# Sharing the last products of a V job and a K job in a fused attention and feed-forward kernel

## The chip, the cores and the metric

One core of one Trainium2 chip runs the whole program. The metric is the device time of one launch in microseconds. The kernel before takes 3293.26 us (median of three runs, 3292.49 to 3294.58).

## The reference, cut to what matters

Two decoder layers on `x` of 32 batches x 100 rows x 256. Each layer is a cross-attention over 361 context rows of 192 values, and then a feed-forward part (a mixture of eight experts in layer 0, a fake-quantised gated MLP in layer 1). Only the attention is touched by the change:

```
q = heads(layernorm(x) @ Wq)            # 16 heads of 64
k = heads(context @ Wk);  v = heads(context @ Wv)      # context: 361 x 192
attn = softmax(q @ k.T * scale)         # layer 1: where(mask, ., -inf) first, and gamma, beta on the layernorm
x = x + (attn @ v) @ Wo + bo
```

The contraction of K and V is over 192 context values: 128 main ones and a rest of 64.

## The kernel before, in words

`kernel` builds four phases, one after the other: attention of layer 0, experts, attention of layer 1, MLP. `attention_phase` (L63) is used for both attentions. It is a software pipeline over 32 batches; each batch is one call of `body` on each engine. The engines are synchronised by semaphores written out by hand, and each engine executes its own list strictly in the order in which the functions below emit it.

A body has 16 half steps `s`, one per head. On TensorE an even half step `s` does the scores of heads s and s+1 (`scores`), then the products with V of heads s-4 and s-3 (`values`), then one projection job of the next batch. An odd half step does the transposes of the probabilities of heads s-3 and s-2 (`transpose_probs`), then one projection job of the next batch. The projection jobs are, by half step: V0 K0 V1 K1 V2 K2 V3 K3 Q0 K4 Q1 K5 V4 K6 V5 K7 (`JOBS`, L60 and on). Two more jobs go in at fixed half steps: at `XT_STEP` = 5 the transposes of the normalised x of the next batch ("xt"), ahead of K2, and at `O_STEP` = 7 the output projection of the previous batch ("o"), ahead of K3.

All these jobs write to two PSUM banks, `ring_ps`, taken in turn. `slot_number` counts the jobs in their order in the body, so a job waits until the bank of the job before the last has been emptied (`take_slot`, `ring_free`). A V job is emptied by one ScalarE pass (L424). A K or Q job is emptied by ScalarE into the f16 high part (L417, L420), and then by VectorE into the f16 low part (L512, L516); `ring_free` comes with the second. The xt job is emptied by ScalarE (L408 or L405), the output by VectorE (L556).

Because two jobs in a row never have the same bank, and xt stands between V2 and K2, K2 takes the bank of V2. The output between V3 and K3 gives K3 the bank of V3, and Q0 the bank of the output.

The values are split into f16 high and low parts, so a K or V job is five products: for the 128 main values high x high, high x low and low x high, and two for the rest. The rest has 64 values, and all its tiles hold them twice, in partitions 0 to 63 and 64 to 127. `c_stack` holds the high part of the context's rest in partitions 0 to 63 and the low part in 64 to 127. Product 4 is `c_stack` by the high part of the weights' rest, product 5 is `c_stack` by its low part (L657 and L658 for K, L676 and L677 for V). A K product streams 361 columns, a V product 512. Scores are products over 64 rows (one head), head s in array rows 0 to 63 and head s+1 in rows 64 to 127, to two different banks.

ScalarE's order in a body: at even s the exponentials of heads s and s+1 (L436, each followed by a read of its accumulator), then the evacuation of that half step's jobs; at odd s the evacuation of that half step's jobs. After the jobs of half step 2 comes `evac_av` (L442, the high part of the previous batch's attention output, heads 8 to 15), after those of half step 10 the same for heads 0 to 7 of this batch. After the jobs of half step 3 comes `context_hi` (L384, L385), the f16 high parts of the context of batch b+2.

VectorE's order: at even s the row maxima of two heads (`row_max`: L531 in layer 0, L528 twice in layer 1); at odd s two copies of transposed probabilities (L542) and a reciprocal (L536), at half steps 3 and 11 `hidden_lo` (L547), which waits for `evac_av`; then the low parts (L512, L516) or the output sum (L556) of the jobs of the half step before. The low part of K7 stands at the end of the body, so before the next body's first row maximum. Layernorm work of the next batch stands at half steps 0, 1 and (layer 1) 3. GpSimd multiplies the probabilities (L330), scales the context at half step 2, makes its low part (L318) at half step 4 and splits xt at half step 6.

In layer 0 the scores of heads s and s+1 wait for the exponentials of the two heads before (`exp_done`), which read the score banks. In layer 1 they wait only for the row maxima, which copy the scores to `masked`.

Of the kernel before, what the change touches and what calls it, by code (L numbers as in the profile page):

```python
# [24 lines left out]
F16 = mybir.dt.float16  # L25
I32, U32 = mybir.dt.int32, mybir.dt.uint32
ALU = mybir.AluOpType
ACT = mybir.ActivationFunctionType
AX = mybir.AxisListType

P = 128
BATCH, SEQ, DIM = 32, 100, 256
KEYS, CTX = 361, 192
HEADS, HEAD = 16, 64
# [3 lines left out]
LAST_KEYS = KEYS - 2 * P  # L38
# [15 lines left out]

T_LAG, AV_LAG = 2, 4
PT_RING = 4
O_STEP, XT_STEP = 7, 5

LN_STEPS = (0, 1, 2, 3)
K_JOBS, Q_JOBS, V_JOBS = 8, 2, 6  # L60
# [2 lines left out]
def attention_phase(nc, name, x_in, x_out, ctx_main, ctx_rem, wq, wk_main, wk_rem, wv_main, wv_rem, wo,  # L63
# [5 lines left out]
    with ExitStack() as ctx:  # L69
        def sb(label, shape, dt):  # L70
            return ctx.enter_context(nc.sbuf_tensor(f"{name}_{label}", shape, dt))
# [3 lines left out]
        def sem(label):  # L75
            used_semaphores.append(ctx.enter_context(nc.semaphore(f"{name}_{label}")))
            return used_semaphores[-1]
# [7 lines left out]
        wkv_rem_lo = sb("wkv_rem_lo", [P, 2, INNER], F16)  # L85
# [21 lines left out]
        c_rem = sb("c_rem", [P, 2, KEYS], F32)  # L107
        c_hi = sb("c_hi", [P, 2, KEYS], F16)
        c_lo = sb("c_lo", [P, 2, KEYS], F16)
        c_stack = sb("c_stack", [P, 2, KEYS], F16)  # L110
        xt32 = sb("xt32", [P, 2 * SEQ], F32)
        xt_hi, xt_lo = sb("xt_hi", [P, 2 * SEQ], F16), sb("xt_lo", [P, 2 * SEQ], F16)

# [11 lines left out]
        def bank(label):  # L125
            return ctx.enter_context(nc.psum_tensor(f"{name}_{label}", [P, 512], F32))

        score_ps = ctx.enter_context(nc.psum_tensor(f"{name}_score", [P, 2, 512], F32))
        ring_ps = [bank(f"ring{i}") for i in range(2)]
# [13 lines left out]
        xb_ready, c_scaled, c_his, c_los, c_ready = (sem(s) for s in ("xb_ready", "c_scaled", "c_his", "c_los", "c_ready"))  # L143
        xth_ready, xt_ready = sem("xth_ready"), sem("xt_ready")
        ring_full = [sem(f"ring_full{i}") for i in range(2)]
# [9 lines left out]
        JOBS = [job for j in range(K_JOBS) for job in (OTHERS[j], ("k", j))]  # L155
# [3 lines left out]
        def step_slots(s, project, output):  # L159

            out = []
            if output and s == O_STEP:
                out.append(("o", 0))
            if project and s == XT_STEP:
                out.append(("xt", 0))
            if project:
                out.append(JOBS[s])
            return out

        def slot_number(b, slot, kind):  # L170

            if kind == "prologue":
                n = ([("xt", 0)] + JOBS).index(slot)
                return n % 2, n // 2
            base = len(JOBS) + 1
            if kind == "tail":
                n = base + PER_BODY * (BATCH - 1) - 1 + 1
                return n % 2, n // 2
            order = [x for s in range(HEADS) for x in step_slots(s, kind != "last", kind != "first")]
            n = base + order.index(slot)  # L180
            if kind != "first":
                n -= 1
            return n % 2, n // 2 + (PER_BODY // 2) * b
# [5 lines left out]
        def alone(eng, semaphore, value):  # L189


            eng.wait_ge(semaphore, value)
            if not isinstance(value, int):
                carry(eng)
# [32 lines left out]
        with nc.Block() as block:  # L227
# [153 lines left out]
            def _(act):  # L381
                def context_hi(n, par):
                    alone(act, c_scaled, n + 1)
                    nc.scalar.activation(c_hi[:, par, :], c_main[:, par, :], ACT.Copy)  # L384
                    nc.scalar.activation(c_stack[:, par, :], c_rem[:, par, :], ACT.Copy).then_inc(c_his, 1)  # L385

                context_hi(0, 0)

                for k, (src, dst) in enumerate(((0, wq_hi), (1, wkv_hi), (0, wkv_rem_hi))):
# [84 lines left out]
            def _(dve):  # L474
# [83 lines left out]

                def context_stack_lo(n, par):
                    alone(dve, c_his, n + 1)  # L560
                    nc.vector.tensor_tensor(c_stack[HEAD:P, par, :], c_rem[HEAD:P, par, :], c_stack[HEAD:P, par, :],
                                            ALU.subtract).then_inc(c_ready, 1)

                layernorm_stats(0, 0, 0)
# [61 lines left out]
            def _(pe):  # L626
                def take_slot(slot, kind, b):

                    bk, used = slot_number(b, slot, kind)
                    if not (isinstance(used, int) and used == 0):  # L630
                        pe.wait_ge(ring_free[bk], used)
                    return bk
# [6 lines left out]
                                                   ident[0:SEQ, 0:SEQ])  # L639
                    last.then_inc(ring_full[bk], 1)  # L640

                def job(slot, par, kind, n, b):

                    what, j = slot
                    bk = take_slot(slot, kind, b)
                    if slot == JOBS[0]:
                        pe.wait_ge(c_los, n + 1)
                        pe.wait_ge(c_ready, n + 1)
                    if slot == ("q", 0):
                        pe.wait_ge(xt_ready, n + 1)  # L650
                    if what == "k":
                        cols = slice(P * j, P * (j + 1))
                        out = ring_ps[bk][:, 0:KEYS]
                        nc.tensor.matmul(out, wkv_hi[:, 0, cols], c_hi[:, par, :], start=True, stop=False)  # L654
                        nc.tensor.matmul(out, wkv_hi[:, 0, cols], c_lo[:, par, :], start=False, stop=False)
                        nc.tensor.matmul(out, wkv_lo[:, 0, cols], c_hi[:, par, :], start=False, stop=False)
                        nc.tensor.matmul(out, wkv_rem_hi[:, 0, cols], c_stack[:, par, :], start=False, stop=False)  # L657
                        last = nc.tensor.matmul(out, wkv_rem_lo[:, 0, cols], c_stack[:, par, :], start=False, stop=True)  # L658
                    if what == "q":
                        for g in range(4):  # L660
                            out = ring_ps[bk][:, SEQ * g:SEQ * (g + 1)]
                            for t in range(2):
                                w = slice(INNER * t + P * (4 * j + g), INNER * t + P * (4 * j + g + 1))
                                xs = slice(SEQ * t, SEQ * (t + 1))
                                nc.tensor.matmul(out, wq_hi[:, w], xt_hi[:, xs], start=(t == 0), stop=False)  # L665
                                nc.tensor.matmul(out, wq_hi[:, w], xt_lo[:, xs], start=False, stop=False)
                                last = nc.tensor.matmul(out, wq_lo[:, w], xt_hi[:, xs], start=False, stop=(t == 1))
                    if what == "v":
                        t, c = j // 2, j % 2
                        rows = LAST_KEYS if t == 2 else P  # L670
                        keys, cols = slice(P * t, P * t + rows), slice(512 * c, 512 * (c + 1))
                        out = ring_ps[bk][0:rows, :]
                        nc.tensor.matmul(out, c_hi[:, par, keys], wkv_hi[:, 1, cols], start=True, stop=False)  # L673
                        nc.tensor.matmul(out, c_hi[:, par, keys], wkv_lo[:, 1, cols], start=False, stop=False)
                        nc.tensor.matmul(out, c_lo[:, par, keys], wkv_hi[:, 1, cols], start=False, stop=False)
                        nc.tensor.matmul(out, c_stack[:, par, keys], wkv_rem_hi[:, 1, cols], start=False, stop=False)  # L676
                        last = nc.tensor.matmul(out, c_stack[:, par, keys], wkv_rem_lo[:, 1, cols], start=False, stop=True)  # L677
                    last.then_inc(ring_full[bk], 1)

# [68 lines left out]
                def body(b, par, half, kind):  # L748
                    for s in range(HEADS):
                        if s % 2 == 0:  # L750
                            scores(b, par, s)
                            if s >= AV_LAG:
                                values(b, par, s - AV_LAG)
                            elif kind != "first":
                                values(b - 1, 1 - par, HEADS + s - AV_LAG)
                        else:
                            for h in (s - 1 - T_LAG, s - T_LAG):
                                if h >= 0:
                                    transpose_probs(b, h)
                                elif kind != "first":  # L760
                                    transpose_probs(b - 1, HEADS + h)
                        for slot in step_slots(s, kind != "last", kind != "first"):
                            if slot[0] == "xt":
                                transpose_x(kind, b + 1, b)
                            elif slot[0] == "o":
                                output(b - 1, kind, b)
                            else:
                                job(slot, 1 - par, kind, b + 1, b)

                each_batch(pe, body)  # L770
                values(last_b, 1, HEADS - AV_LAG)
# [1269 lines left out]
```

## Time and profile before

| | |
|---|---|
| median of three runs | 3293.26 us |
| the profiled execution's own time | 3291.94 us |
| its span, first to last instruction | 3290.1 us |
| TensorE busy in the span | 2774.9 us (84%) |
| VectorE, ScalarE, GpSimd busy | 1931.1, 1595.4, 1084.7 us |
| mean granted TensorE clock | 0.928 of full |

How to read it: times are microseconds from the start of the span unless marked ns. PE is TensorE's matmuls, PEld its weight loads, DVE VectorE, ACT ScalarE, POOL GpSimd. Matmuls are pipelined, so what one costs is the distance between two starts, not its own duration. A line is `line engine operation out<-in partitions x elements`. The two attentions take about the first 1115 us and the stretch from about 1920 to 3080 us.

### The profile page before, as it was taken

To read this page: it belongs to the slowest core of one execution; us is meant where nothing else is said; L and a number is where in the kernel's file an instruction comes from. 1 tells how busy PE (TensorE), PEld (TensorE's weight loads), DVE (VectorE), ACT (ScalarE), POOL (GpSimd) and SP (SyncE) were. 2 spreads that over 40 slices of the span, in tenths; PEclk is the share of its full clock that TensorE was granted. 3 is DMA by queue.
4 is the path that set the end of the run, shared out by engine and by line. 5 is a ranking of instruction groups with operands and counts; after the bars stand their busy time and mean duration, and the time that the engine had idled before them with its cause. 6 is when DMAs were issued, how large, how long until landed. Compare 5 with 4: busy or idle time off the path is not lost. (4 is left out here: it accounts for less than half of the span.)

```text
span 3290.1 us, 78798 instructions
## 1 busy us (share of the span) xinstructions
PE 2774.9 (84%) x25545; PEld 1824.1 (55%) x25546; DVE 1931.1 (59%) x5006; ACT 1595.4 (48%) x4199; POOL 1084.7 (33%) x1909
## 2 busy tenths in 40 slices
PE   6999999999999610899999759999999999999555
PEld 3666666666666410566666426666666666666322
DVE  4666666666666466222222346666666666666597
ACT  4555555555555332333333345555555555555233
POOL 3434343343433200222222234443443343343202
PEclk9999999999999855899999769999999999999775
DMA  2000000000000163000000430000000000000201
GB/s 77 16 22 14 16 18 15 20 14 21 14 15 15 47 206 97 25 28 29 27 29 29 137 108 22 16 14 21 14 14 15 20 14 15 20 14 9 72 0 40
DMA packets 80237, 111.73 MB, mean 34 GB/s; under 512 B 9066, under 2 KB 66362, under 8 KB 79626
## 3 DMA queue, kind: packets, MB, share of 16 engines
q1 hardware_dynamic: 74666, 95.48, 9.3%
q0 software_dynamic: 5472, 14.95, 1.4%
q8 instruction: 60, 0.98, 0.1%
q14 instruction: 39, 0.32, 0.0%
HBM read 86.54 MB, written 23.86 MB: 34 GB/s over the span
## 5 line engine op out<-in xcount | busy, mean ns | idle before, releaser
L330 POOL TENSOR_SCALAR att_probs<-att_probs,att_rinv 100x361 f32<-100x361 f32 x1024 | 592.1, 591 | 1191.1 <-DVE att_rinv L536 1187.9
L542 DVE COPY att_pt<-att_ptps 128x300 f32<-128x300 f32 x1024 | 433.5, 464 | 276.7 <-PE att_ptps L706 273.3
L436 ACT ACTIVATE att_probs<-att_masked,att_negmax 100x361 f32<-100x361 f32 x512 | 301.4, 590 | 378.0 <-DVE att_negmax L528 333.6
L436 ACT ACTIVATE att_probs<-att_score,att_negmax 100x361 f32<-100x361 f32 x512 | 283.5, 559 | 295.1 <-DVE att_negmax L531 293.7
L417 ACT ACTIVATE att_k_hi<-att_ring 128x361 f16<-128x361 f32 x512 | 241.7, 472 | 300.5 <-PE att_ring L658 291.4
L724 PE MATMUL att_av<-att_pt,att_v 128*64 128x100 f32 (+1 forms) x6144 | 378.5, 258 | 3.0 <-DVE att_pt L542 2.8
L528 DVE CUSTOM_DVE_ANT_0 att_masked<-att_score,att_maskb 100x361 f32<-100x361 f32 x512 | 252.1, 530 | 204.7 <-PE att_score L697 198.8
L724 PEld LDWEIGHTS att_av<-att_pt,att_v 128*64 128x64 f32 (+1 forms) x6144 | 278.1, 136 | 142.3 <-issue 136.6
L706 PE MATMUL att_ptps<-att_ident,att_probs 100*128 100x100 f32 x3072 | 352.8, 250 | 3.8 <-POOL att_probs L330 3.3
L706 PEld LDWEIGHTS att_ptps<-att_ident,att_probs 100*128 100x128 f32 x3072 | 309.5, 140 | 75.8 <-POOL att_probs L330 6.9
L531 DVE TENSOR_REDUCE att_negmax<-att_score 100x2 f32<-100x722 f32 x256 | 232.2, 907 | 167.2 <-PE att_score L697 165.8
L512 DVE SCALAR_TENSOR_TENSOR att_k_lo<-att_ring,att_k_hi 128x361 f16<-128x361 f32 x512 | 270.6, 528 | 66.5 <-ACT att_k_hi L417 65.5
L1396 DVE TENSOR_TENSOR experts_z<-experts_bank,experts_up 128x408 f32<-128x408 f32 x114 | 66.4, 582 | 382.3 <-ACT experts_up L1335 382.3
L424 ACT ACTIVATE att_v<-att_ring 128x512 f32<-128x512 f32 (+1 forms) x384 | 224.4, 584 | 18.6 <-PE att_ring L677 18.5
L1449 PE MATMUL experts_bank<-moe_w_hi,experts_xt_hi 128*128 x456 | 158.2, 347 | 55.8 <-issue 55.8
L654 PE MATMUL att_ring<-att_c_hi,att_wkv_hi 128*128 128x361 f16 x512 | 164.7, 322 | 39.2 <-ACT att_v L424 36.5
L665 PE MATMUL att_ring<-att_xt_hi,att_wq_hi 128*128 128x100 f16 x1024 | 147.4, 209 | 49.0 <-DVE att_out L556 48.6
L697 PE MATMUL att_score<-att_k_hi,att_q_hi 64*100 64x361 f16 x1024 | 182.5, 353 | 6.6 <-ACT att_probs L436 6.2
L1335 ACT ACTIVATE experts_up<-experts_bank 128x408 f32<-128x408 f32 x114 | 58.3, 511 | 254.8 <-PE experts_bank L1452 254.8
L673 PE MATMUL att_ring<-att_wkv_hi,att_c_hi 128*128 128x512 f16 (+1 forms) x384 | 155.2, 404 | 28.5 <-DVE att_wkv_rem_lo L479 13.7
L658 PE MATMUL att_ring<-att_c_stack,att_wkv_rem_lo 128*128 128x361 f16 x512 | 163.3, 319 | 0.0
L657 PE MATMUL att_ring<-att_c_stack,att_wkv_rem_hi 128*128 128x361 f16 x512 | 163.2, 319 | 0.0
(280 smaller groups left out, 6546.5 us busy)
## 6 DMA issues: line engine op xcount, KB each, us to landing
route_w_stage<-in_moe_w SPq DMA_DIRECT2D x64, 316.0 KB, 3.3
att_c_main<-in_ctx_main SPq DMA_DIRECT2D x64, 180.5 KB, 2.6
att_c_rem<-in_ctx_rem SPq DMA_DIRECT2D x64, 180.5 KB, 2.6
rows<-att_out SPq DMA_DIRECT2D x64, 100.0 KB
sum_y<-moe_y SPq DMA_DIRECT2D x10, 640.0 KB, 9.6
att_x<-in_x SPq DMA_DIRECT2D x32, 100.0 KB
route_x<-rows SPq DMA_DIRECT2D x5, 640.0 KB, 5.4
moe_xn<-route_xn SPq DMA_DIRECT2D x5, 640.0 KB, 3.8
```

What stands on the lines that cost most here:

```text
L330: nc.gpsimd.tensor_scalar(probs[:, h % 4, 0:KEYS], probs[:, h % 4, 0:KEYS], rinv[:, h:h + 1], 1.0, ALU.mult, ALU.mult).then_inc(norm_done, 1)
L417: nc.scalar.activation(k_hi[:, par, j, :], ring_ps[bk][:, 0:KEYS], ACT.Copy, scale=K_EVAC).then_inc(hi_done, 1)
L424: last = nc.scalar.activation(v_sb[0:rows, par, t, 512 * c:512 * (c + 1)], ring_ps[bk][0:rows, :], ACT.Copy, scale=V_EVAC)
L436: nc.scalar.activation(probs[:, h % 4, 0:KEYS], src, ACT.Exp, scale=sign, bias=negmax[:, h:h + 1], accum_out=rowsum[:, h:h + 1]).then_inc( ...
L512: last = nc.vector.scalar_tensor_tensor(k_lo[:, par, j, :], ring_ps[bk][:, 0:KEYS], K_EVAC, k_hi[:, par, j, :], ALU.mult, ALU.subtract)
L528: last = nc.vector.tensor_tensor_reduce(masked[:, r, :], score_ps[0:SEQ, r, 0:KEYS], maskb[:, :], -1.0, 3.0e38, ALU.add, ALU.min, negmax[: ...
L531: last = nc.vector.tensor_reduce(negmax[:, h0:h0 + 2], score_ps[0:SEQ, :, 0:KEYS], AX.X, ALU.max, negate=True)
L542: nc.vector.tensor_copy(pt_sb[:, h % PT_RING, :], pt_ps[h % 2][:, 0:KEY_TILES * SEQ]).then_inc(pt_done, 1)
L654: nc.tensor.matmul(out, wkv_hi[:, 0, cols], c_hi[:, par, :], start=True, stop=False)
L697: last = nc.tensor.matmul(score_ps[0:SEQ, r, 0:KEYS], q[rows, par, cols], keys[rows, par, j, :], start=(k == 0), stop=(k == 2))
L706: last = nc.tensor.transpose(pt_ps[h % 2][:, SEQ * t:SEQ * (t + 1)], probs[:, h % 4, P * t:P * (t + 1)], ident[0:SEQ, 0:SEQ])
L724: last = nc.tensor.matmul(out, v_sb[0:rows, par, t, HEAD * h:HEAD * (h + 1)], pt_sb[0:rows, h % PT_RING, SEQ * t:SEQ * (t + 1)], start=(t ...
```

## The change

The fifth product of some V jobs is held back, and made together with the fifth product of the K job of the next half step. Both now use only the high part of the context's rest (64 rows): V's fifth product in array rows 0 to 63, K's in rows 64 to 127, one right after the other, to the two banks of the ring. The low x low part of the rest is no longer computed in these jobs. The pairs are V0/K0, V1/K1, V3/K3, V4/K6 and V5/K7 (`SHARED_STEPS` names the half step of each K job); V2/K2 is not, since both use one bank. The output goes from half step 7 to 9, ahead of K4, so that V3 and K3 are neighbours; Q1 then takes the output's bank. V's `ring_full` is raised by the held-back product, in the next half step. The prologue makes its jobs as before.

A tile `c_rem_hi` with the high part in all 128 partitions is new. ScalarE makes it with one more pass in `context_hi`; its pass for `c_stack` now covers 64 partitions.

```
-O_STEP, XT_STEP = 7, 5
+O_STEP, XT_STEP = 9, 5
+SHARED_STEPS = (1, 3, 7, 13, 15)
...
+        c_rem_hi = sb("c_rem_hi", [P, 2, KEYS], F16)
...
-                    nc.scalar.activation(c_stack[:, par, :], c_rem[:, par, :], ACT.Copy).then_inc(c_his, 1)
+                    nc.scalar.activation(c_stack[0:HEAD, par, :], c_rem[0:HEAD, par, :], ACT.Copy)
+                    nc.scalar.activation(c_rem_hi[:, par, :], c_rem[:, par, :], ACT.Copy).then_inc(c_his, 1)
...
-                    nc.vector.tensor_tensor(c_stack[HEAD:P, par, :], c_rem[HEAD:P, par, :], c_stack[HEAD:P, par, :],
+                    nc.vector.tensor_tensor(c_stack[HEAD:P, par, :], c_rem[HEAD:P, par, :], c_rem_hi[HEAD:P, par, :],
...
+                def finish_v(slot, par, kind, b):
+                    j = slot[1]
+                    bk, _ = slot_number(b, slot, kind)
+                    t, c = j // 2, j % 2
+                    rows = LAST_KEYS if t == 2 else P
+                    keys, cols = slice(P * t, P * t + rows), slice(512 * c, 512 * (c + 1))
+                    nc.tensor.matmul(ring_ps[bk][0:rows, :], c_rem_hi[0:HEAD, par, keys], wkv_rem_lo[0:HEAD, 1, cols],
+                                     start=False, stop=True).then_inc(ring_full[bk], 1)
...
-                def job(slot, par, kind, n, b):
+                def job(slot, par, kind, n, b, partner=None):
...
-                        last = nc.tensor.matmul(out, wkv_rem_lo[:, 0, cols], c_stack[:, par, :], start=False, stop=True)
+                        if partner is None:
+                            last = nc.tensor.matmul(out, wkv_rem_lo[:, 0, cols], c_stack[:, par, :], start=False, stop=True)
+                        else:
+                            finish_v(partner, par, kind, b)
+                            upper = slice(HEAD, P)
+                            last = nc.tensor.matmul(out, wkv_rem_lo[upper, 0, cols], c_rem_hi[upper, par, :], start=False, stop=True)
...
+                        if partner is not None:
+                            return
                         last = nc.tensor.matmul(out, c_stack[:, par, keys], wkv_rem_lo[:, 1, cols], start=False, stop=True)
...
-                                job(slot, 1 - par, kind, b + 1, b)
+                                partner = None
+                                if s - s % 2 + 1 in SHARED_STEPS:
+                                    partner = JOBS[s - 1 if s % 2 == 1 else s + 1]
+                                job(slot, 1 - par, kind, b + 1, b, partner)
```

## Rows read from the trace of the kernel before

**Rows 1.** Windows of both attentions: start:end, length, busy us by engine, clock, DMA.

```profile
400.00:600.00 200.00, 194.38 (x1985) 130.95 (x1983) 130.44 (x291) 111.74 (x312) 78.42 (x141) 1.00 0.06 17
2350.00:2550.00 200.00, 185.94 (x1890) 124.67 (x1889) 130.82 (x421) 109.27 (x302) 79.81 (x145) 1.00 0.05 15
```

**Rows 2.** Timeline of TensorE, one batch of layer 0: start, duration, instruction, idle before.

```profile
588.15 0.36 PE L697 MATMUL att_score<-att_k_hi,att_q_hi 64*100 64x361 f16 x2
...
591.88 0.36 PE L697 MATMUL att_score<-att_k_hi,att_q_hi 64*100 64x361 f16 x2
...
593.81 0.38 PE L676 MATMUL att_ring<-att_wkv_rem_hi,att_c_stack 128*128 128x512 f16 x1
...
594.24 0.68 PE L706 MATMUL att_ptps<-att_ident,att_probs 100*128 100x100 f32 x6
...
595.22 0.32 PE L657 MATMUL att_ring<-att_c_stack,att_wkv_rem_hi 128*128 128x361 f16 x1
595.37 0.32 PE L658 MATMUL att_ring<-att_c_stack,att_wkv_rem_lo 128*128 128x361 f16 x1
595.62 0.36 PE L697 MATMUL att_score<-att_k_hi,att_q_hi 64*100 64x361 f16 x2
595.81 0.32 PE L697 MATMUL att_score<-att_k_lo,att_q_hi 64*100 64x361 f16 x2
...
599.09 0.33 PE L654 MATMUL att_ring<-att_c_hi,att_wkv_hi 128*128 128x361 f16 x1 [0.26 <-ACT att_v L424]
...
608.33 0.22 PE L665 MATMUL att_ring<-att_xt_hi,att_wq_hi 128*128 128x100 f16 x1 [0.67 <-DVE att_out L556]
```

**Rows 3.** Timeline of ScalarE, half steps 2 to 4 of that batch.

```profile
594.70 0.59 ACT L424 ACTIVATE att_v<-att_ring 128x512 f32<-128x512 f32 x1
595.18 0.51 ACT L442 ACTIVATE att_ot_hi<-att_av 128x400 f16<-128x400 f32 x1
...
596.10 0.50 ACT L384 ACTIVATE att_c_hi<-att_c_main 128x361 f16<-128x361 f32 x1
596.49 0.50 ACT L385 ACTIVATE att_c_stack<-att_c_rem 128x361 f16<-128x361 f32 x1
597.35 0.56 ACT L436 ACTIVATE att_probs<-att_score,att_negmax 100x361 f32<-100x361 f32 x1 [0.36 <-DVE att_negmax L531]
...
598.44 0.59 ACT L424 ACTIVATE att_v<-att_ring 128x512 f32<-128x512 f32 x1
```

**Rows 4.** Timeline of VectorE, half steps 3 and 4 of that batch.

```profile
595.72 0.57 DVE L547 SCALAR_TENSOR_TENSOR att_ot_lo<-att_av,att_ot_hi 128x400 f16<-128x400 f32 x1
596.33 0.91 DVE L531 TENSOR_REDUCE att_negmax<-att_score 100x2 f32<-100x722 f32 x1
```

**Rows 5.** Timeline of ScalarE, start of that batch.

```profile
588.25 0.47 ACT L417 ACTIVATE att_k_hi<-att_ring 128x361 f16<-128x361 f32 x1 [0.46 <-PE att_ring L658]
590.23 0.57 ACT L436 ACTIVATE att_probs<-att_score,att_negmax 100x361 f32<-100x361 f32 x1 [1.50 <-DVE att_negmax L531]
...
591.22 0.20 ACT L436 ACTIVATION_READ_ACCUMULATOR att_probs<-att_score,att_negmax 100x1 f32 x1
```

**Rows 6.** Timeline of VectorE, start of that batch.

```profile
588.76 0.53 DVE L512 SCALAR_TENSOR_TENSOR att_k_lo<-att_ring,att_k_hi 128x361 f16<-128x361 f32 x1 [0.61 <-ACT att_k_hi L417]
589.21 0.90 DVE L531 TENSOR_REDUCE att_negmax<-att_score 100x2 f32<-100x722 f32 x1
```

**Rows 7.** Timeline of TensorE, one batch of layer 1: its first scores, K1, K2.

```profile
2308.37 0.36 PE L697 MATMUL att_score<-att_k_hi,att_q_hi 64*100 64x361 f16 x2
...
2315.04 0.33 PE L654 MATMUL att_ring<-att_c_hi,att_wkv_hi 128*128 128x361 f16 x1
...
2320.53 0.33 PE L654 MATMUL att_ring<-att_c_hi,att_wkv_hi 128*128 128x361 f16 x1 [0.95 <-ACT att_v L424]
```

**Rows 8.** Timeline of VectorE, that batch: the low part of K0.

```profile
2314.45 0.53 DVE L512 SCALAR_TENSOR_TENSOR att_k_lo<-att_ring,att_k_hi 128x361 f16<-128x361 f32 x1
```

**Rows 9.** Timeline of ScalarE, that batch: V1 evacuated.

```profile
2315.82 0.58 ACT L424 ACTIVATE att_v<-att_ring 128x512 f32<-128x512 f32 x1
```

## The prediction

> **What bounds the kernel now.** The windows come first. In 200 us of the first attention TensorE is busy for 194.38, in 200 us of the second for 185.94, both at the full clock (1.00 granted, so 2.4 GHz), while VectorE stands at 131 and ScalarE at 112 and 109 [rows 1]. So TensorE sets the pace, with small gaps. The timeline of one batch then shows what its gaps wait for. In layer 0 there are two per batch: 0.26 us ahead of K2, until ScalarE has emptied V2 from the bank that K2 takes, and 0.67 us ahead of Q0, until VectorE has emptied the output [rows 2]. In layer 1 the first of them is 0.95 us [rows 7]. The question is then whether the products saved are worth more than what the later end of V does to these waits.
>
> In what follows T0, T2, T4 are the starts of the scores of heads 0, 2, 4 (half steps 0, 2, 4) of a batch. In layer 0 T0 = 588.15, T2 = 591.88, T4 = 595.62, so a pair of half steps takes 3.73 us [rows 2].
>
> **What is removed.** A K product starts 0.15 us after the one before (595.22 to 595.37); a V product takes 0.215 (593.81 to 594.24 are two) [rows 2]. Whether two half-row products overlap is shown by the scores: two of 361 columns each start with the next two 0.19 us later (595.62 to 595.81), where two one after the other would take 0.30 [rows 2]. So V's and K's fifth product together should take V's 0.215, and the 0.15 of K's goes. Five pairs a batch, 31 batches projected in the pipeline, two layers: 310 pairs x 0.153 = 47.4 us, 0.765 us per batch. That is the most there is to win.
>
> From K5 to the scores 0.25 us pass instead of 0.15 (595.37 to 595.62) [rows 2]: going from products over all rows to half-row ones costs about 0.10. It is paid before the scores today; after the change it is paid before V's fifth product, and the scores follow in half rows. I count nothing. By the Trainium skill ("TensorEngine Tiling (Array Packing)", Key Properties) a change of tiling mode drains the engine, a change of tile doesn't; the trace agrees with the 0.10. If the pair and the scores were two modes to it, each pair would pay the 0.10 once more: 31 us in all. This is rival D below.
>
> **What is moved: V's end.** V's `ring_full` comes with the held-back product, half a step later. That product starts about 0.24 us before the scores of the next even half step and is busy 0.38 [rows 2]; K0's evacuation starts 0.10 after T0 (588.25) [rows 5], V's product being 0.06 longer I take T + 0.18 for the start of V's evacuation. On ScalarE, in order, K's evacuation now stands behind V's: V's takes 0.48 to the next start (594.70 to 595.18) [rows 3], so K's starts at T + 0.66, not T + 0.10: 0.56 late. At half steps 4, 8 and 14 that is covered: the exponentials wait for the row maximum, in layer 0 until T + 1.7. V's bank is free at T + 0.8, and the next V job starts at T + 1.28 (V1's fourth product is at 593.81, T2 + 1.93, less three of 0.215) [rows 2]. Two places have no such cover.
>
> **Place one, layer 0, K2.** At half step 2 `evac_av` (L442) stands on ScalarE behind the evacuation of V1, and VectorE's `hidden_lo` (L547) waits for it, with the row maximum of heads 4 and 5 behind it in the queue. Today: V1 emptied from 594.70, L442 from 595.18 to 595.69, L547 from 595.72, maximum from 596.33 (T4 + 0.71), exponential from 597.35 (T4 + 1.73), V2 emptied from 598.44 to 599.03, K2 at 599.09 (T4 + 3.47) after a wait of 0.26 [rows 2 to 4]. Every step of this chain follows the one before without a gap. After: V1 emptied from T4 + 0.18, L442 from 0.66 to 1.17, L547 from 1.20, maximum from 1.81, exponential from 2.83, V2 emptied from 3.92 to 4.51, K2 at T4 + 4.57. So K2 comes 1.10 us later against T4, all of it as a longer wait: about 1.36 instead of 0.26.
>
> The added pass for `c_rem_hi` lies in the same stretch. Like passes start 0.39 apart (596.10 to 596.49) [rows 3]. ScalarE would be through V1, L442, K1 and three passes at T4 + 0.18 + 0.48 + 0.4 + 0.4 + 3 x 0.39 = 2.6, before the 2.83 at which the maximum is there. I count it at nothing; if L547 were not the later one, the price would be the 2.6 and not less than 0.9 late. Its other cost is twice 0.4 us in the prologue.
>
> **Place two, layer 0, T2.** Scores of heads 2 and 3 wait for the exponentials of heads 0 and 1. VectorE's low part of K7 stands before the first maximum. Today: K7 emptied by ScalarE at T0 + 0.10, low part at T0 + 0.61, maximum T0 + 1.06, exponential T0 + 2.08, the second one's accumulator read until T0 + 3.27 [rows 5, 6], against T2 = T0 + 3.73 [rows 2]. After: all of it 0.56 late, so T0 + 3.83, while TensorE would be ready at 3.73 - 0.15 = 3.58. T2 comes at T0 + 3.89: the saving of this pair is lost, and 0.16 more. With the restart behind a wait I take 0.2; from below it is bounded by -0.15 (no wait), from above by 0.56 - 0.15 = 0.4.
>
> **Layer 0 per batch:** +0.2 (T0 to T2), -0.15 (T2 to T4), +1.10 (K2), -0.15 each for V3/K3, V4/K6, V5/K7: +0.7 us.
>
> **Layer 1.** The scores don't wait for the exponentials, so place two is not there. But VectorE is full between its first maximum and the low part of K0 (two maxima in two passes each and three layernorm steps), and K1 needs that bank: today the low part ends at 2314.98 and K1 starts at 2315.04 [rows 7, 8], T0 + 6.67. K7's low part 0.55 late shifts the whole row, so K1 comes at T0 + 7.22. T4 is today K1 + 0.86 (four times 0.15 and 0.25) = T0 + 7.53; with V's 0.215 in place of one 0.15 it is T0 + 8.14. V1 is emptied at T4 + 0.18 = T0 + 8.32, today at 2315.82 = T0 + 7.45 [rows 9]: 0.87 late, and the same chain (L442, L547, second layernorm step, maximum, exponential, V2 emptied) hands this to K2, today T0 + 12.16 [rows 7], then 13.03. Both savings up to there are in the 0.87. The other three pairs save 0.46, and VectorE, which today has the low part of Q1 late in half step 11, gets it done sooner against TensorE, which waits longer at Q1 itself: an estimate of 0.2 more. Layer 1 per batch: +0.87 - 0.46 - 0.2 = +0.2 us, my softest term: from -0.3 (nothing of place two's shift arrives) to +0.6.
>
> **The output at half step 9.** Its 24 products cost the same. VectorE empties it after the maximum of heads 10 and 11 instead of 8 and 9, and Q1 waits for it instead of Q0: 0.67 us either way [rows 2]. K3 and K4 get other banks, each empty in time. Q0 needs xt's split, and starts sooner without the output ahead of it: 0.86 for K2, 3.58 and 1.28 make 5.7 us from K2 to Q0 instead of 9.24 (599.09 to 608.33) [rows 2]. That is enough for one pass of ScalarE and two of GpSimd over 200 columns (361 columns take ScalarE 0.50 [rows 3]): nothing. SP's store of the row and GpSimd's bias sum come two half steps later and nobody waits for them.
>
> **Sum.** 31 x (0.7 + 0.2) = 27.9 us, and 0.8 for the prologue: about +29. The profiled execution took 3291.94 (span 3290.1 and 1.84 around it) and would take 3321; the median before is 1.3 above it, so I predict 3322 us.
>
> **Rivals.** B: the saving stands and the delays are hidden, because V's end is noticed sooner than T + 0.18 or because TensorE's work ahead of K2 gives back what is lost. For it speaks the 97% of layer 0 [rows 1]: an engine so full usually pays back each product. Against it: the chain to K2 is already late by 0.26 and has no gap. It decides at one point: if the two places together cost less than the 0.765 us saved per batch, the kernel gets faster. At full effect: -47, 3246 us. C: the two fifth products don't overlap, unlike the scores. Then the places keep their price and each pair outside the waits loses its 0.153, some 4 of 5: +38, 3360. D: the pair pays the mode change once more, +28 where it isn't covered by a wait: 3350. E: the two sides cancel, place one at 0.7 instead of 1.1 and layer 1 at -0.3: 31 x (0.3 - 0.3), 3293.
>
> **How the numbers follow.** A, the forecast, 70%, its own range 3305 to 3338 (place one between 0.9 and 1.3, layer 1 between -0.1 and +0.6). B 12%, spread between 3246 and 3286. C and D 9%. E 9%. Within 0.2% (6.6 us) is what can't be told from no change. Faster 0.12, same 0.10, slower 0.78. The range for 8 in 10 takes D in and stops above E: 3297 to 3350.
>
> **What would show it.** In the changed kernel's timeline: one pair L677/L658 per shared job, both over 64 rows and starting within 0.05 us, and the scores 0.2 to 0.25 after them. TensorE's wait ahead of K2 on ScalarE's V evacuation 1.3 to 1.4 us in layer 0 and about 1.4 to 1.8 in layer 1; L442 starting after the scores of heads 4 and 5 began, not before. A wait of about 0.3 us at T2 in layer 0 on an exponential, and of 0.7 at Q1 instead of Q0. From T4 to K2 4.57 us in layer 0, where it was 3.47. Wrong if K2's wait stays under 1 us: then the chain over L442 and L547 has slack that I don't see. Wrong too if the second of the pair starts 0.2 us after the first.

## The result and the profile after

The changed kernel takes 3336.44 us (median of four, 3333.97 to 3340.13) against 3293.81: 1.013 of the time before, 95% interval 1.011 to 1.015, so 43 us slower. Forecast were 29 us slower. The profiled execution took 3333.97 us, its span is 3332.2, 42.1 more than before.

Windows of the changed kernel, the same two stretches as [rows 1]:

```profile
400.00:600.00 200.00, 188.29 (x1952) 128.73 (x1951) 125.60 (x283) 109.89 (x310) 76.33 (x137) 1.00 0.06 17
2350.00:2550.00 200.00, 181.40 (x1890) 124.90 (x1887) 129.82 (x418) 110.26 (x301) 76.59 (x139) 1.00 0.06 17
```

TensorE is less busy than before in both (188.29 for 194.38, 181.40 for 185.94). In layer 0 it also gets fewer instructions done in the 200 us (1952 for 1985), though each batch has as many as before. The products saved have become waits, and more.

The added lines shift the numbering: the scores, L697 before, are L717 now, V's evacuation (L424) is L427, K's (L417) L420, `evac_av` (L442) L445, the exponential (L436) L439, `hidden_lo` (L547) L550, the maximum (L531) L534, K's low part (L512) L515, the output sum (L556) L559. L652 and L676 are the two shared products, L667 is the first product of a K job, L670 its fourth, L641 is xt.

Timeline of TensorE in a batch of layer 0 of the changed kernel, from the scores at T0 = 596.22 over T2 = 600.21 and T4 = 603.75 to K2 [rows 2]:

```profile
596.22 0.40 PE L717 MATMUL att_score<-att_k_hi,att_q_hi 64*100 64x361 f16 x2
...
600.21 0.36 PE L717 MATMUL att_score<-att_k_hi,att_q_hi 64*100 64x361 f16 x2 [0.19 <-ACT att_probs L439]
...
603.33 0.32 PE L670 MATMUL att_ring<-att_c_stack,att_wkv_rem_hi 128*128 128x361 f16 x1
603.58 0.39 PE L652 MATMUL att_ring<-att_wkv_rem_lo,att_c_rem_hi 64*128 64x512 f16 x1
603.58 0.32 PE L676 MATMUL att_ring<-att_c_rem_hi,att_wkv_rem_lo 64*128 64x361 f16 x1
603.75 0.38 PE L717 MATMUL att_score<-att_k_hi,att_q_hi 64*100 64x361 f16 x2
...
606.91 0.39 PE L641 MATMUL att_ring<-att_ident,att_xn 100*128 100x100 f32 x2
608.27 0.33 PE L667 MATMUL att_ring<-att_c_hi,att_wkv_hi 128*128 128x361 f16 x1 [0.96 <-ACT att_v L427]
```

The pair itself works: V's and K's fifth product start together (603.58 both), and the scores follow 0.17 us later, so the two cost less than one V product. T2 comes at T0 + 3.99 and waits 0.19 us for an exponential (4.11 and 0.31 in every other batch); K2 comes at T4 + 4.52, where it was T4 + 3.47. Of these 1.05 us, 0.30 lie ahead of xt, which comes at T4 + 3.17 for 2.87 before, because it waits for the low part of K1; the rest is in the wait ahead of K2, 0.96 for 0.26.

Timeline of ScalarE there [rows 3]:

```profile
604.00 0.60 ACT L427 ACTIVATE att_v<-att_ring 128x512 f32<-128x512 f32 x1 [0.84 <-PE att_ring L652]
604.50 0.50 ACT L445 ACTIVATE att_ot_hi<-att_av 128x400 f16<-128x400 f32 x1
604.88 0.48 ACT L420 ACTIVATE att_k_hi<-att_ring 128x361 f16<-128x361 f32 x1
...
606.02 0.50 ACT L388 ACTIVATE att_c_rem_hi<-att_c_rem 128x361 f16<-128x361 f32 x1
606.53 0.56 ACT L439 ACTIVATE att_probs<-att_score,att_negmax 100x361 f32<-100x361 f32 x1
```

And of VectorE [rows 4]:

```profile
605.03 0.57 DVE L550 SCALAR_TENSOR_TENSOR att_ot_lo<-att_av,att_ot_hi 128x400 f16<-128x400 f32 x1 [1.21 <-ACT att_ot_hi L445]
605.52 0.90 DVE L534 TENSOR_REDUCE att_negmax<-att_score 100x2 f32<-100x722 f32 x1
```

Both engines now stand still for V1: ScalarE 0.84 us, VectorE 1.21, where neither waited before.

The distance from one output sum (L556, now L559) to the next is the length of a batch. Read off the timeline of VectorE for all 64 batches, it gives the table on which most readings below rest (us per batch in the steady stretch; for layer 1 the mean of batches of both parities, those at a lowered clock counted apart):

| kernel | layer 0 | layer 1 | layer 1, lowered clock |
|---|---|---|---|
| before | 33.91 | 35.74 | none |
| changed | 34.55 | 36.08 | 8 batches, 37.5 to 37.8 |

So of the 42.1 us of the span 31 x 0.64 = 20 lie in layer 0, 31 x 0.34 = 11 in layer 1, and 8 x 1.57 = 12.6 in the batches whose clock fell (43 by this sum, which takes all 31 batches as steady ones). That last part was not forecast. Timeline of TensorE in such a batch of layer 1, its first scores, K1, xt, K2 and the scores behind it:

```profile
2332.26 0.40 PE L717 MATMUL att_score<-att_k_hi,att_q_hi 64*100 64x361 f16 x2
...
2339.58 0.33 PE L667 MATMUL att_ring<-att_c_hi,att_wkv_hi 128*128 128x361 f16 x1 [0.80 <-DVE att_k_lo L515]
...
2344.13 0.39 PE L641 MATMUL att_ring<-att_ident,att_xn 100*128 100x100 f32 x2 [0.61 <-DVE att_k_lo L515]
2345.47 0.33 PE L667 MATMUL att_ring<-att_c_hi,att_wkv_hi 128*128 128x361 f16 x1 [0.95 <-ACT att_v L427]
...
2346.34 0.51 PE L717 MATMUL att_score<-att_k_hi,att_q_hi 64*100 64x361 f16 x2
2346.64 0.51 PE L717 MATMUL att_score<-att_k_lo,att_q_hi 64*100 64x361 f16 x2
```

The products of these scores start 0.30 us apart, not 0.15: half speed. The windows of that stretch (busy time of TensorE first, the granted clock third from the end):

```profile
2340.00:2345.00 5.00, 3.91 (x36) 2.25 (x33) 3.47 (x12) 4.30 (x13) 2.08 (x4) 1.00 0.00 0
2345.00:2350.00 5.00, 4.53 (x27) 2.36 (x28) 2.11 (x7) 2.75 (x8) 2.21 (x4) 0.66 0.00 0
2350.00:2355.00 5.00, 5.00 (x68) 4.03 (x66) 3.07 (x10) 2.54 (x8) 1.11 (x2) 1.00 0.00 0
```

The clock goes from 2.4 to 1.2 GHz for about 3.4 us after a stretch in which TensorE was busy for 3.91 of 5 us, and comes back. The waits alone don't decide it. The batch before this one has the same waits (0.78, 0.61 and 0.95 us) and its clock stays up; its windows at the same place:

```profile
2304.10:2309.10 5.00, 3.91 (x36) 2.26 (x34) 3.48 (x12) 4.31 (x13) 2.07 (x4) 1.00 0.00 0
2309.10:2314.10 5.00, 4.53 (x41) 2.76 (x43) 3.03 (x10) 2.80 (x8) 2.22 (x4) 1.00 0.00 0
```

### The profile page after: what moved, and what is told of

Same layout as the page of the kernel before. It is cut to its first block and busy times, and to the rows that moved or that the text cites. A ratio compares the mean times of both kernels' runs of the same rounds, so it can differ in the third digit from the quotient of the medians.

```text
span 3332.2 us, 78862 instructions
## 1 busy us (share of the span) xinstructions
PE 2755.4 (83%) x25545; PEld 1831.7 (55%) x25546; DVE 1922.7 (58%) x5006; ACT 1624.1 (49%) x4263; POOL 1088.8 (33%) x1909
## 5 line engine op out<-in xcount | busy, mean ns | idle before, releaser
L439 ACT ACTIVATE att_probs<-att_masked,att_negmax 100x361 f32<-100x361 f32 x512 | 301.4, 590 | 323.1 <-DVE att_negmax L531 321.5
L439 ACT ACTIVATE att_probs<-att_score,att_negmax 100x361 f32<-100x361 f32 x512 | 283.0, 558 | 237.4 <-DVE att_negmax L534 217.7
L531 DVE CUSTOM_DVE_ANT_0 att_masked<-att_score,att_maskb 100x361 f32<-100x361 f32 x512 | 252.6, 531 | 208.7 <-PE att_score L717 202.9
L420 ACT ACTIVATE att_k_hi<-att_ring 128x361 f16<-128x361 f32 x512 | 240.8, 470 | 247.8 <-PE att_ring L672 247.8
L534 DVE TENSOR_REDUCE att_negmax<-att_score 100x2 f32<-100x722 f32 x256 | 231.8, 906 | 182.4 <-PE att_score L717 181.8
L515 DVE SCALAR_TENSOR_TENSOR att_k_lo<-att_ring,att_k_hi 128x361 f16<-128x361 f32 x512 | 271.0, 529 | 108.1 <-ACT att_k_hi L420 107.1
L427 ACT ACTIVATE att_v<-att_ring 128x512 f32<-128x512 f32 (+1 forms) x384 | 227.7, 593 | 198.5 <-PE att_ring L652 180.4
L667 PE MATMUL att_ring<-att_c_hi,att_wkv_hi 128*128 128x361 f16 x512 | 164.9, 322 | 81.3 <-ACT att_v L427 58.6
L717 PE MATMUL att_score<-att_k_hi,att_q_hi 64*100 64x361 f16 x1024 | 192.3, 334 | 12.2 <-ACT att_probs L439 10.8
L717 PE MATMUL att_score<-att_k_hi,att_q_lo 64*100 64x361 f16 x1024 | 183.4, 317 | 0.0
L717 PE MATMUL att_score<-att_k_lo,att_q_hi 64*100 64x361 f16 x1024 | 183.2, 317 | 0.0
```

The lines of the kernel that those rows point to most:

```text
L420: nc.scalar.activation(k_hi[:, par, j, :], ring_ps[bk][:, 0:KEYS], ACT.Copy, scale=K_EVAC).then_inc(hi_done, 1)
L427: last = nc.scalar.activation(v_sb[0:rows, par, t, 512 * c:512 * (c + 1)], ring_ps[bk][0:rows, :], ACT.Copy, scale=V_EVAC)
L439: nc.scalar.activation(probs[:, h % 4, 0:KEYS], src, ACT.Exp, scale=sign, bias=negmax[:, h:h + 1], accum_out=rowsum[:, h:h + 1]).then_inc( ...
L515: last = nc.vector.scalar_tensor_tensor(k_lo[:, par, j, :], ring_ps[bk][:, 0:KEYS], K_EVAC, k_hi[:, par, j, :], ALU.mult, ALU.subtract)
L531: last = nc.vector.tensor_tensor_reduce(masked[:, r, :], score_ps[0:SEQ, r, 0:KEYS], maskb[:, :], -1.0, 3.0e38, ALU.add, ALU.min, negmax[: ...
L534: last = nc.vector.tensor_reduce(negmax[:, h0:h0 + 2], score_ps[0:SEQ, :, 0:KEYS], AX.X, ALU.max, negate=True)
```

## The experiments

Ten kernels, each timed in three rounds beside the kernel before (3293.3 to 3294.1 us in these runs). Each is the changed kernel with the edit shown; none leaves work out, and the tenth repeats some. Behind each time stands its ratio to the kernel before, with the 95% interval. The expectations were written with the trace of the changed kernel known; from the fifth experiment on, those of the first four too.

**The move of the output alone**, and the added ScalarE pass:

```
-SHARED_STEPS = (1, 3, 7, 13, 15)
+SHARED_STEPS = ()
```

> No pair is shared; only the output at half step 9 and the added pass for c_rem_hi are left. My theory (two places, K2 and the start of a batch, make the loss; V's late end is the cause): the move itself costs nothing, and in layer 1 about 0.2 us per batch is won where V4 waited for the low part of Q1: 3287 to 3294 us. Rival M (the moved output or the added ScalarE pass makes the loss): 3310 us or more.

Measured 3288.69 us, ratio 0.9987 (0.9978 to 0.9997). Layer 0 is at 33.91 as before, layer 1 at 35.55: 0.19 less, as estimated for V4's wait. So neither the move nor the pass for `c_rem_hi` makes the loss by itself.

**Pair V1/K1 alone.**

```
+SHARED_STEPS = (3,)
```

> Only V1/K1 is shared. My theory: this one pair carries nearly all of layer 0's loss, +1.03 at K2 less 0.16 saved, 31 x 0.87 = 27 us, and in layer 1 V1's evacuation goes from T4 - 0.09 to T4 + 0.25, less 0.15 saved, 31 x 0.2 = 6: 3326 us. Rival (each pair costs alike, 43 / 5): 3302 us.

Measured 3346.23 us (1.016, 1.014 to 1.018): one shared pair is slower than all five, and 20 us more than was expected. Layer 0 is at 34.77, 0.86 over before where 0.87 were expected. Layer 1 is at 35.94 (+0.20, as expected), and 14 batches of the profiled execution are at 37.4 to 37.7, which makes the other 20 us. Equal shares per pair (3302) are out.

**Pair V5/K7 alone.**

```
+SHARED_STEPS = (15,)
```

> Only V5/K7 is shared. My theory: the low part of K7 comes 0.6 us later. Layer 0: scores of heads 2 and 3 wait for the exponentials, +0.2 against 0.16 saved: nothing. Layer 1: VectorE hands 0.6 on to K1, less 0.16: 31 x 0.45 = 14 us: 3305 to 3312 us, and up to 12 more if the granted clock falls in some batches as it does with all five pairs. Rival (each pair costs alike): 3302 in both layers equally, 4 us each.

Measured 3308.38 us (1.004, 1.003 to 1.006). Layer 0 34.03 (+0.12), layer 1 36.01 (+0.46 over the kernel with the output moved). No batch at a lowered clock. The larger part of the loss is in layer 1, as the theory has it.

**The other three pairs.**

```
+SHARED_STEPS = (1, 7, 13)
```

> V0/K0, V3/K3 and V4/K6 are shared, not the two pairs at the two places. My theory: each saves 0.15 us per batch and nothing waits for V's late end: 62 x 0.46 = 28 us, with up to 6 more from the output's move in layer 1: 3259 to 3268 us, faster than the kernel before. Rival (late V ends cost at every pair): 3310 us or more. Rival C (the two products don't overlap): 3293 us.

Measured 3261.04 us (0.990, 0.989 to 0.992), faster than before. Layer 0 33.39 (-0.52), layer 1 35.22 (-0.34 against the output moved alone). Three pairs were expected at 0.46: where nothing waits for V, they pay in full in layer 0 and for three quarters in layer 1. There K1 waits for VectorE, and what V0/K0 saves ahead of it is partly waited away: K1's wait is 0.06 and 0.38 us in batches in turn, for 0.00 and 0.20 before.

**`evac_av` ahead of V1's evacuation** on ScalarE, with all five pairs:

```
+                        if kind != "first" and s == AV_LAG - 2:
+                            evac_av(b - 1, 1)
                         for slot in step_slots(s, kind != "last", kind != "first"):
...
-                        if kind != "first" and s == AV_LAG - 2:
-                            evac_av(b - 1, 1)
```

> All five pairs, and ScalarE does evac_av of half step 2 before V1's evacuation, not behind it. My theory (the chain V1, L442, hidden_lo, maximum, exponential, V2, K2 makes place one): VectorE gets hidden_lo in time; what is left at K2 is ScalarE's own row of V1, K1 and three context passes, exponential at T4 + 2.4 instead of 2.8 in layer 0 and instead of 3.2 in layer 1. 13 us less in layer 0, some 25 in layer 1, and the batches with a lowered clock (12 us) gone: 3285 to 3300 us. Rival (the added context pass is what K2 waits for): no gain over the changed kernel, 3330 us or more.

Measured 3283.64 us (0.997, 0.996 to 0.998), 53 less than the changed kernel and just below the range expected. Layer 0 34.02 (-0.53), layer 1 35.20 (-0.88), no batch at a lowered clock. Timeline of ScalarE in that kernel:

```profile
594.29 0.50 ACT L445 ACTIVATE att_ot_hi<-att_av 128x400 f16<-128x400 f32 x1
595.24 0.60 ACT L427 ACTIVATE att_v<-att_ring 128x512 f32<-128x512 f32 x1 [0.45 <-PE att_ring L652]
...
596.87 0.50 ACT L388 ACTIVATE att_c_rem_hi<-att_c_rem 128x361 f16<-128x361 f32 x1
597.26 0.55 ACT L439 ACTIVATE att_probs<-att_score,att_negmax 100x361 f32<-100x361 f32 x1
```

of VectorE, and the scores that start T4 on TensorE:

```profile
594.97 0.55 DVE L550 SCALAR_TENSOR_TENSOR att_ot_lo<-att_av,att_ot_hi 128x400 f16<-128x400 f32 x1
595.71 0.91 DVE L534 TENSOR_REDUCE att_negmax<-att_score 100x2 f32<-100x722 f32 x1 [0.19 <-PE att_score L717]
594.98 0.37 PE L717 MATMUL att_score<-att_k_hi,att_q_hi 64*100 64x361 f16 x2
```

L445 no longer waits for V1, and the maximum waits for its scores alone. The exponential now starts at once behind L388: ScalarE's own row binds at K2, 2.3 us after T4. K2 comes at T4 + 4.00 in layer 0, for 4.52 in the changed kernel.

The edit does two things at once: it lets VectorE go on, and it takes L445's 0.4 us out of ScalarE's row behind V1. So the time alone doesn't tell the two apart, and the rival's "no gain" would not have followed from it. The timelines do: in the changed kernel the exponential starts 0.51 us behind L388 (606.02 to 606.53), here 0.39 (596.87 to 597.26). There the maximum was the later one by 0.12 us. So in the changed kernel the chain over L445 bound at K2, with ScalarE's three context passes close behind it.

**K7's low part behind the first maximum** of the next body, with all five pairs:

```
                             row_max(b, s)
+                            if s == 0 and kind != "first":
+                                before = "first" if isinstance(b, int) and b == 1 else "mid"
+                                job(b, par, JOBS[-1], before, b - 1)
...
-                    if kind != "last":
-                        job(b + 1, 1 - par, JOBS[-1], kind, b)
```

> All five pairs, and VectorE makes the low part of K7 behind the first row maximum of the next body, not ahead of it. My theory (place two is the maximum behind K7's low part): layer 0 wins 0.37 us per batch, layer 1 0.6: 30 us, and perhaps the batches with a lowered clock: 3295 to 3308 us. Rival (place two is TensorE's own wait, not VectorE's order): 3330 us or more.

Measured 3306.33 us (1.004, 1.003 to 1.005), 30 less than the changed kernel. Layer 0 34.10 (-0.45), layer 1 35.65 (-0.43, 0.6 were expected); six batches are still at a lowered clock.

**Both mends**, that is the edits of the last two together.

> All five pairs with both orders mended, but the context's high parts still at half step 3. Both mends add: layer 0 34.55 - 0.53 - 0.45 = 33.57 us per batch, layer 1 36.07 - 0.87 - 0.42 = 34.8, no batch with a lowered clock: 3254 us; the 0.5 us of layer 0 against the version with the context moved (33.06) is what the three context passes on ScalarE cost at K2. Rival (the mends share one cause and don't add): 3265 us or more.

Measured 3254.82 us (0.988, 0.987 to 0.990). The 33.06 in the expectation is from the next version, which was measured earlier. Layer 0 33.57, layer 1 34.77, both to 0.03 what the sum gave. The two places are two causes.

**Both mends, and the context's high parts two half steps later**, when ScalarE is idle (`context_hi` at half step 5, `context_stack_lo` at 7, `context_lo` at 8; of the edits the first is shown):

```
-                        if s == 3 and kind in ("first", "mid"):
+                        if s == 5 and kind in ("first", "mid"):
                             context_hi(b + 2, par)
```

> All five pairs with both orders mended as in the two runs before, and the context's high parts made at half step 5 (its low parts at 8 on GpSimd and 7 on VectorE) instead of 3, so that ScalarE has nothing but V1 and K1 ahead of the exponentials of heads 4 and 5. My theory: all five savings arrive, 62 x 0.77 = 47 us, and in layer 1 waits that the kernel before had at K2 get shorter too: 3225 to 3248 us. Rival (something else binds once these are gone, for example V's bank at half steps 2 and 4): 3255 us or more.

Measured 3241.03 us (0.984, 0.982 to 0.986), the best version: 53 us faster than before, 95 faster than the changed kernel. Layer 0 33.06, layer 1 34.76. Against before that is 0.85 less per batch in layer 0, the five products and a little more, with K2 at T4 + 3.49, as before. In layer 1 it is 0.98 less: K2 comes at T4 + 4.12 for 4.62, since xt no longer waits, and V4's wait is gone, while K1 waits 0.6 us where it waited 0.0 or 0.2. The three context passes on ScalarE cost 0.51 in layer 0 and nothing in layer 1. So place one in layer 0, 1.05 us, is two things of one size: 0.52 go with the order of L445, and 0.51 with the context passes behind it.

**K's fifth product in the same array rows as V's**, three pairs as in the fourth run:

```
-                            upper = slice(HEAD, P)
+                            upper = slice(0, HEAD)
```

> V0/K0, V3/K3 and V4/K6 shared as in the fourth run (3261 us), but K's fifth product uses array rows 0 to 63 too, like V's, so that the two can't overlap. Theory (the saving is the overlap of two row halves): the 0.15 us of each pair come back, 62 x 0.46 = 28 us: 3286 to 3292 us. Rival (the saving has another reason, for example that half-row products are shorter): stays at 3261 us.

Measured 3286.99 us (0.998, 0.997 to 0.999): 26 us of the fourth run's 32 are given back, and the other 6 are about the 5 that the moved output gives alone (first run); layer 0 33.86. The saving is the overlap of two row halves. Timeline of TensorE at such a pair:

```profile
589.98 0.39 PE L652 MATMUL att_ring<-att_wkv_rem_lo,att_c_rem_hi 64*128 64x512 f16 x1
589.99 0.35 PE L717 MATMUL att_score<-att_k_hi,att_q_hi 64*100 64x361 f16 x1
...
590.21 0.31 PE L676 MATMUL att_ring<-att_c_rem_hi,att_wkv_rem_lo 64*128 64x361 f16 x1
```

K's product (L676) starts 0.23 us behind V's, in the same rows. The score product of the other half starts 0.01 behind V's.

**The clock.** V1/K1 alone, as in the second run, and TensorE makes the transposes of the next x four times over, into the same place, while it waits for K2's bank:

```
-                    for t in range(2):
+                    for t in (0, 1) * 4:
                         last = nc.tensor.transpose(ring_ps[bk][:, t * SEQ:(t + 1) * SEQ], xn[:, LNS - 1, t * P:(t + 1) * P],
```

> Only V1/K1 shared, as in the second run (3346 us, 15 of 31 batches of layer 1 1.57 us longer at a lowered clock), and TensorE makes the two transposes of the next x four times over instead of once, ahead of K2, where it waits anyway (0.95 us). Theory (the clock falls because TensorE idles at xt and K2): with the wait filled no batch falls, 24 us less in spite of more work: 3320 to 3326 us. Rival (the clock falls for another reason): 3340 us or more.

Measured 3327.85 us (1.010, 1.009 to 1.012): more work, and 18 us less than without it, where 20 to 26 were expected (the second run has 14 such batches, not 15). Layer 1 stays at 35.95, and none of its batches is at a lowered clock. Timeline of TensorE there:

```profile
2349.15 0.90 PE L641 MATMUL att_ring<-att_ident,att_xn 100*128 100x100 f32 x8 [0.61 <-DVE att_k_lo L515]
2350.49 0.33 PE L667 MATMUL att_ring<-att_c_hi,att_wkv_hi 128*128 128x361 f16 x1 [0.43 <-ACT att_v L427]
```

The wait ahead of K2 is 0.43 us, not 0.95, and the clock stays at 1.00. In the second run, without the filling, a stretch at the same place of a batch reads (busy first, clock third from the end):

```profile
2530.00:2535.00 5.00, 3.53 (x33) 2.17 (x33) 3.53 (x12) 4.31 (x13) 2.04 (x4) 1.00 0.00 0
2535.00:2540.00 5.00, 4.91 (x30) 2.58 (x31) 1.78 (x6) 2.42 (x8) 2.18 (x4) 0.66 0.00 0
```

Put beside each other, the twelve traces show which waits go with a fall in the steady stretch of layer 1 (waits in us, the two values of K1 in batches in turn):

| kernel | K1 | xt | K2 | batches that fell |
|---|---|---|---|---|
| before, output moved | 0.00, 0.20 | 0.25 | 0.95 | none |
| V5/K7 alone | 0.50, 0.56 | 0.25 | 0.95 | none |
| V1/K1 alone | 0.11, 0.41 | 0.61 | 0.95 | 14 |
| changed | 0.80, 0.78 | 0.61 | 0.95 | 8 |
| K7's low part later | 0.63 | 0.61 | 0.95 | 6 |
| V1/K1 alone, wait filled | 0.11, 0.41 | 0.61 | 0.43 | none |
| `evac_av` first | 0.81, 0.78 | none | 0.90 | none |
| both mends | 0.63 | none | 0.90 | none |

The two runs with three pairs are as the first row, with 0.06 and 0.38 or 0.00 and 0.23 at K1, the best version as the last. Only the kernels with 0.61 ahead of xt and 0.95 ahead of K2 have falls, whatever K1 waits.

## Why the prediction was right, and where it was not

**What is removed: right.** Both products start together. The 0.15 us per pair is about what the fourth run won (0.17 in layer 0, 0.11 in layer 1) and the ninth gave back.

**No second mode change: right.** The scores follow the pair after 0.17 us, less than V's 0.215. From K1's fourth product (L670, 603.33) to the pair it is 0.25, as it was from K1's fifth product to the scores, so this price is paid once, as counted. Rivals C and D are out.

**V's end at T + 0.18, place one: right, slightly too small.** V1's evacuation starts at T4 + 0.25 (604.00 for 603.75). The maximum then starts at T4 + 1.77 and the exponential at T4 + 2.78, for 1.81 and 2.83 worked out: 0.07 later at the start, and 0.12 less between L550 and the maximum. That 0.12 was a wait for the scores, read as part of the chain: in the kernel before the maximum started 0.61 us behind L547, and 0.49 now, so "without a gap" was not so at this step. K2 at T4 + 4.52, worked out 4.57. The second and fifth runs and the timelines beside them show that the chain over L445 is the cause. The sum that put ScalarE's own row ahead of the maximum, 2.6 against 2.83, had the order right and the distance too large: 0.12 us.

**The wait ahead of K2: wrong as a sign.** Forecast were 1.3 to 1.4 us in layer 0 and 1.4 to 1.8 in layer 1, and the prediction calls itself wrong if that wait stays under 1 us. It is 0.96 and 0.95. What the prediction took from it, slack in the chain, is not there: K2's start is within 0.05 us of the forecast. The sign left out that xt, ahead of K2, waits too, for the low part of K1, which VectorE makes behind the same late maximum; 0.30 of the 1.05 us in layer 0 are ahead of xt, and in layer 1 xt waits 0.61 us. The signs at Q1 (0.67 us) and for L445 (604.50, behind T4) came as written.

**Place two: right, slightly too small.** T2 at T0 + 3.99 or 4.11 in batches in turn, worked out 3.89; 0.10 of it is V5's evacuation, which starts at T0 + 0.28 and not 0.18. The third run has this delay by itself, and the sixth removes it. Layer 0 came to +0.64 per batch, forecast +0.7.

**Layer 1: right in sign, 0.14 too low.** +0.34 for +0.2. K2 comes at T0 + 13.2 (2345.47 against a T0 of 2332.26), worked out 13.03, 0.07 of it ahead of T4 and 0.11 behind; the estimate for V4 was 0.2, the first run shows 0.19.

**The term that was missing.** I took TensorE's clock as 1.00 throughout, because it was so in [rows 1] with a wait of 0.95 us at K2 [rows 7], and gave the longer waits their own length only. With xt and K2 waiting 0.61 and 0.95 us one behind the other, the clock fell to 1.2 GHz behind K2 in 8 batches of the profiled execution, 1.57 us each: 12.6 us, which is nearly the whole distance between 29 and 42 (the two layers were off by -2 and +4 us). Filling one of the two waits removed every fall (tenth run), and so did every order in which xt no longer waits. By the Trainium skill ("TensorE: Matmul & The Clock Gate", A second HAM failure mode: psum-queue depth-cycling) short idles of TensorE between groups of matmuls can come so often that its clock goes down and up again, and the price is paid between the bursts; the traces of this case agree that waits under 1 us can do it. How many batches fall from run to run can't be told from one trace per kernel; the spread of the times doesn't tell it either, since the first run, without a fallen batch in its trace, spreads as widely (3285.55 to 3292.38). Open stays why only some batches fall, when all of one kernel have the same waits and TensorE is busy as long (3.91 of 5 us in one that fell and in one that didn't), and so why V1/K1 alone has 14 such batches and the changed kernel 8. In both traces most falls are in neighbouring batches: 12 of the 14 in a row, 5 of the 8.

Rival B fell on the point that was named for it: the two places cost 1.1 + 0.4 us, more than 0.765 (4.52 for 3.47, and 3.99 for the 3.58 at which TensorE was ready). Its argument (an engine so full pays back each product) holds for the three pairs of the fourth run alone.

## What to carry to other kernels

A product deferred to share the array also defers its bank's `full`, and everything that stands behind that evacuation in an in-order queue: before moving a signal, list what is queued behind the instruction that waits for it on each engine, and move that ahead first. Here the same shared products made the kernel 43 us slower or 53 us faster, with nothing changed but the order on ScalarE, VectorE and GpSimd. A wait ahead of one job can also hold what stands before it: look at every job that waits on the late engine, not at the last alone. And a wait of TensorE should be priced twice when another stands close to it: once for itself, and once for the clock, which may fall (1.57 us per fall here) or may not.

## What the runs showed of the hardware

Two products in different row halves overlap fully even with unequal lengths (512 and 361 columns, both starting at 603.58). The two scores behind them are recorded 0.17 and 0.23 us later, sooner and later than the 0.215 that V's product takes by itself, so each half seems to be free when its own product is through. In the ninth run a score product of the free row half is recorded at 589.99, 0.22 us ahead of K's product of the other half (590.21), which stands before it in program order. So "strictly in the order", as the kernel's description ahead of the prediction has it, does not hold for the recorded starts of TensorE's products across the two halves.

TensorE's granted clock fell to half although no single wait was longer than 1.0 us, and 0.5 us of superfluous transposes in one of the waits kept it up.
